# Two-head attention sweeps: the sums of each sweep on VectorE instead of GpSimd, with 14 mixed chunks of 32

**Profile.** The page is one execution under the profiler, slowest core; times in us unless marked ns, Lnnn a source line. Parts: engine busy times, 40 slices in busy tenths (PEclk is TensorE's granted clock), DMA queues, the critical chain, the costliest instruction groups (busy, mean ns, idle before and its releaser), DMA issues. The chain is left out here.

```text
span 1332.9 us, 24944 instructions
## 1 busy us (share of the span) xinstructions
PE 1145.4 (86%) x9291; PEld 741.4 (56%) x9291; DVE 1170.1 (88%) x1397; ACT 864.4 (65%) x1126; POOL 200.4 (15%) x129
## 2 busy tenths in 40 slices
PE   3899999999899999899996382989897989799793
PEld 0344444444344444344442252989897989799793
DVE  5999989989889898698895569999999999999995
ACT  4766566655466565366531156979897989788792
POOL 3920000000000000000000012050505042332500
PEclk9999999999999999899999686999998999899987
DMA  8645455444345454344300043014203410440000
GB/s 272 223 138 175 128 161 170 129 158 134 124 155 175 128 174 144 111 127 159 96 33 2 2 180 138 2 47 176 97 1 112 153 71 1 169 164 2 12 7 17
DMA packets 36999, 148.90 MB, mean 112 GB/s; under 512 B 6645, under 2 KB 11381, under 8 KB 30709
## 3 DMA queue, kind: packets, MB, share of 16 engines
q1 hardware_dynamic: 36856, 147.02, 32.7%
HBM read 111.22 MB, written 35.72 MB: 110 GB/s over the span
## 5 line engine op out<-in xcount | busy, mean ns | idle before, releaser
L1153 PE MATMUL psum<-vals,hmat 128*128 128x165 f16 x4096 | 436.2, 239 | 72.6 <-DVE hmat L1225 41.2
L1156 PE MATMUL psum<-vals,mask 128*128 128x132 f16 x2048 | 427.3, 223 | 0.0
L1153 PEld LDWEIGHTS psum<-vals,hmat 128*128 128x128 f16 x4096 | 322.7, 98 | 79.8 <-DVE hmat L1225 49.3
L560 DVE TENSOR_TENSOR acc<-psum,acc 128x1024 f32<-128x1024 f32 x256 | 313.1, 1223 | 48.7 <-PE psum L319 36.6
L319 PE MATMUL psum<-pick,hparts 128*128 128x512 f16 x1024 | 265.8, 382 | 0.3 <-DVE pick L541 0.2
L256 ACT CAST rest_code<-psum 128x512 f16<-128x512 f32 x256 | 151.2, 591 | 160.8 <-PE psum L338 160.8
L350 PE MATMUL psum<-rest_pick,hparts 128*128 128x512 f16 x1024 | 251.4, 379 | 4.4 <-DVE acc L569 4.4
L248 ACT CAST code<-psum 128x512 f16<-128x512 f32 x256 | 150.3, 587 | 135.6 <-PE psum L304 126.7
L1176 ACT ACTIVATE step<-wh,dbig 128x1024 bf16<-128x1024 f32 x192 | 203.4, 1138 | 37.2 <-DVE hmat L1225 36.4
L1176 ACT ACTIVATE step<-srow,dbig 128x1024 bf16<-128x1024 f32 x192 | 202.5, 1139 | 25.7 <-DVE hmat L1225 19.7
L1156 PEld LDWEIGHTS psum<-vals,mask 128*128 128x128 f16 x2048 | 205.7, 100 | 0.0
(11 more groups left out here) (153 smaller groups left out, 960.5 us busy)
## 6 DMA issues: line engine op xcount, KB each, us to landing
adjs<-in_adj_t SPq DMA_DIRECT2D x128, 512.0 KB, 3.8
mask_t_dram<-mask_t SPq DMA_DIRECT2D x32, 1024.0 KB, 6.7
mask<-mask_t_dram SPq DMA_DIRECT2D x16, 2048.0 KB, 8.4
srow<-s_dram SPq DMA_DIRECT2D x4, 1024.0 KB, 6.0
wh<-s_dram SPq DMA_DIRECT2D x4, 1024.0 KB, 10.6
out_x<-wh SPq DMA_DIRECT2D x4, 512.0 KB, 3.3
last_row<-rest_code SPq DMA_DIRECT2D x64, 1.0 KB, 2.2
xs<-in_x SPq DMA_DIRECT2D x1, 256.0 KB, 3.0
```

The lines of the kernel that those rows point to most:

```text
L560: nc.vector.tensor_tensor(acc_of(u), near_ps[s % 2], acc_of(u), ALU.max).then_inc(maxed, 1)
L1153: nc.tensor.matmul(banks[b][:, k * CH:(k + 1) * CH], m[:, k, b * P:(b + 1) * P], vals[:, c, 2 * a + k, :], start=(c == 0 and k == 0), stop ...
L1156: last = nc.tensor.matmul(banks[b][:, 2 * CH:CO], mask[:, c, b * P:(b + 1) * P], vals[:, c, 2 * a:2 * a + 2, CB:CH], start=False, stop=(c ...
```

**Old kernel.**

| what | value |
|---|---|
| median of 3 runs | 1334.22 us (1334.19 to 1335.5) |
| profiled execution, its own time | 1334.57 us |
| its span | 1332.9 us |
| mean granted TensorE clock | 0.956 |
| busy of the span: TensorE, VectorE, ScalarE, GpSimd | 86%, 88%, 65%, 15% |
| first sums (L1105) of the first and of the seventh sweep start at | 883.8 and 1251.8 us: 61.3 us a sweep |
| L1219 on VectorE, both heads, 128 of them | mean 1308 ns |
| L1222 on VectorE, one head, 128 of them | mean 1453 ns (64) and 1406 ns (64) |
| L1225 on VectorE, one head, 128 of them | mean 883 ns |
| L1176 on ScalarE, 30 in one unbroken stretch | 31.36 us |
| matmuls from 1103 to 1118 us, granted clock 1.00 | 224 in 15.00 us of busy time |

**Reference program.**

```python
h = jnp.maximum(_layernorm(x, axis=-1), 0.0)
x = x + _L0_gnn_ref(h, adj)            # maximum over neighbours
h = jnp.maximum(_layernorm(x, axis=-1), 0.0)
# attention: N = 4096, H = 4, D = 32
Wh = (h @ W).reshape(N, H, D)
e = s_src[:, None, :] + s_dst[None, :, :]
e = jnp.where(e >= 0, e, ALPHA * e)
e = jnp.where(adj[:, :, None] > 0, e, NEG_INF)
attention = jax.nn.softmax(e, axis=1)
h_prime = jnp.einsum('ijh,jhd->ihd', attention, Wh)
return x + jax.nn.elu(h_prime.reshape(N, H * D))
```

**Modification.** GpSimd's program of the attention is gone. `add_up` on VectorE does one of ten operations after every second chunk from chunk 4 to 22; two pairs of operations are fused (L1104 with L1105), the rest is as before. 14 of the 32 chunks are mixed instead of 16. The exponential of ScalarE comes after chunk 24 instead of at the end of the sweep, the two last operations of a group after chunk 28 of the same sweep instead of after chunk 6 of the next.

```diff
@@ -1078,41 +1078,26 @@
         step_ready, hmat_ready, hmat_free, swept, fin_free = (
             sem("step_ready"), sem("hmat_ready"), sem("hmat_free"), sem("swept"), sem("fin_free"))
         cleared = [sem("cleared_by_act"), sem("cleared_by_vec")]
-        den_ready, inv_ready, chain, last_sums = sem("den_ready"), sem("inv_ready"), sem("chain"), sem("last_sums")
-        pool_done = sem("pool_done")
-        quotient_ready, elu_ready = sem("quotient_ready"), sem("elu_ready")
+        summed = sem("summed")
+        elu_ready = sem("elu_ready")
         neg_ready, neg_exp, o_ready, o_out = sem("neg_ready"), sem("neg_exp"), sem("o_ready2"), sem("o_out")
 
+        MIXED = 14
+        mixed_to = [c * MIXED // NC for c in range(NC + 1)]
+
         def both_by_act(c):
-            return c % 2 == 0
+            return mixed_to[c + 1] == mixed_to[c]
 
         def made(s, c):
 
-            return s * (NC + NC // 2) + c + 1 + (c + 1) // 2
-
-        def stepped(s, c, k):
-
-            return s * (NC + NC // 2) + 3 * (c // 2) + (k + 1 if both_by_act(c) else 3)
+            return s * (NC + MIXED) + c + 1 + mixed_to[c + 1]
+
+        def stepped(s, c):
+
+            return s * (2 * NC - MIXED) + 2 * (c + 1) - mixed_to[c + 1]
 
         def blocks_of(t, g):
             return t[:, g * GB:(g + 1) * GB, :]
-
-        def sums(ops, link, g, a):
-            heads = slice(2 * a, 2 * a + 2)
-            low = dsum[:, :, :, 0:C1]
-            for k in range(2):
-                link(ops.tensor_scalar(bsum[:, :, k, :], own_h[:, :, k, 2 * C1:CB], 1.0 / THIRD, None, ALU.mult))
-            link(ops.tensor_tensor(bsum[:], bsum[:], own_h[:, :, :, C1:2 * C1], ALU.add))
-            link(ops.tensor_tensor(dsum[:], own_n, own_h[:, :, :, CB:CH], ALU.subtract))
-            link(ops.tensor_tensor(bsum[:], bsum[:], own_h[:, :, :, 0:C1], ALU.add))
-            link(ops.tensor_tensor(low, low, dsum[:, :, :, C1:CD], ALU.add))
-            link(ops.tensor_tensor(low, low, blocks_of(ratio, g)[:, :, heads].unsqueeze(3).to_broadcast([P, GB, 2, C1]), ALU.mult))
-            link(ops.tensor_tensor(bsum[:], bsum[:], mean[:, heads, :].unsqueeze(1).to_broadcast([P, GB, 2, C1]), ALU.add))
-            link(ops.tensor_tensor(bsum[:], bsum[:], low, ALU.add))
-
-        def quotients(ops, link, a):
-            link(ops.tensor_tensor(o[:, :, 2 * a * D:2 * (a + 1) * D].rearrange("p b (k d) -> p b k d", k=2), bsum[:, :, :, 0:D],
-                                   inv[:].unsqueeze(3).to_broadcast([P, GB, 2, D]), ALU.mult))
 
         def clear_bank(copy, b):
             return copy(own[:, b, :], banks[b][:, 0:CO])
@@ -1183,7 +1168,7 @@
                         clear_bank(nc.scalar.copy, b).then_inc(cleared[0], 1)
 
                 def negative_exp(g):
-                    act.wait_ge(quotient_ready, NP * (g + 1))
+                    act.wait_ge(summed, 10 * NP * (g + 1))
                     nc.scalar.activation(neg, o, ACT.Relu, scale=-1.0).then_inc(neg_ready, 1)
                     act.wait_ge(neg_ready, g + 1)
                     nc.scalar.activation(neg, neg, ACT.Exp, scale=-1.0).then_inc(neg_exp, 1)
@@ -1193,8 +1178,8 @@
                         steps(s, c)
                         if c == 2 and s > 0:
                             clear(s - 1)
-                    if s % NP == 0 and s > 0:
-                        negative_exp(s // NP - 1)
+                        if c == 24 and s % NP == 0 and s > 0:
+                            negative_exp(s // NP - 1)
                 clear(NSW - 1)
                 negative_exp(NIG - 1)
 
@@ -1215,13 +1200,13 @@
                             vec.wait_ge(hmat_free, (NC - 1) * (before // NC) + before % NC + 1)
                     m, st = hmat[n % NHB], step[n % NSB]
                     if both_by_act(c):
-                        vec.wait_ge(step_ready, stepped(s, c, 1))
+                        vec.wait_ge(step_ready, stepped(s, c))
                         nc.vector.tensor_tensor(m[:], st[:], mask[:, c, :].unsqueeze(1).to_broadcast([P, 2, IW]), ALU.min
                                                 ).then_inc(hmat_ready, 1)
                     else:
                         nc.vector.scalar_tensor_tensor(m[:, 0, :], srow[a][:, 0, :], ndcol[:, c, 2 * a:2 * a + 1], mask[:, c, :],
                                                        ALU.is_gt, ALU.mult).then_inc(hmat_ready, 1)
-                        vec.wait_ge(step_ready, stepped(s, c, 1))
+                        vec.wait_ge(step_ready, stepped(s, c))
                         nc.vector.tensor_tensor(m[:, 1, :], st[:, 1, :], mask[:, c, :], ALU.min).then_inc(hmat_ready, 1)
 
                 def clear(s):
@@ -1230,9 +1215,45 @@
                         vec.wait_ge(swept, GB * s + b + 1)
                         clear_bank(nc.vector.tensor_copy, b).then_inc(cleared[1], 1)
 
-                def invert(s):
-                    vec.wait_ge(den_ready, s + 1)
-                    nc.vector.reciprocal(inv[:], bsum[:, :, :, D]).then_inc(inv_ready, 1)
+                PARTS = 10
+
+                def add_up(s, n):
+
+                    g, a = s // NP, s % NP
+                    heads = slice(2 * a, 2 * a + 2)
+                    low = dsum[:, :, :, 0:C1]
+                    if n == 0:
+                        vec.wait_ge(cleared[0], (GB // 2) * (s + 1))
+                        vec.wait_ge(cleared[1], (GB // 2) * (s + 1))
+                    else:
+                        vec.wait_ge(summed, PARTS * s + n)
+                    if n < 2:
+                        ins = nc.vector.scalar_tensor_tensor(bsum[:, :, n, :], own_h[:, :, n, 2 * C1:CB], 1.0 / THIRD,
+                                                             own_h[:, :, n, C1:2 * C1], ALU.mult, ALU.add)
+                    elif n == 2:
+                        ins = nc.vector.tensor_tensor(dsum[:], own_n, own_h[:, :, :, CB:CH], ALU.subtract)
+                    elif n == 3:
+                        ins = nc.vector.tensor_tensor(bsum[:], bsum[:], own_h[:, :, :, 0:C1], ALU.add)
+                        vec.sem_inc(fin_free, 1)
+                    elif n == 4:
+                        ins = nc.vector.tensor_tensor(low, low, dsum[:, :, :, C1:CD], ALU.add)
+                    elif n == 5:
+                        ins = nc.vector.tensor_tensor(low, low, blocks_of(ratio, g)[:, :, heads].unsqueeze(3).to_broadcast(
+                            [P, GB, 2, C1]), ALU.mult)
+                    elif n == 6:
+                        ins = nc.vector.tensor_tensor(bsum[:], bsum[:], mean[:, heads, :].unsqueeze(1).to_broadcast(
+                            [P, GB, 2, C1]), ALU.add)
+                    elif n == 7:
+                        ins = nc.vector.tensor_tensor(bsum[:], bsum[:], low, ALU.add)
+                    elif n == 8:
+                        ins = nc.vector.reciprocal(inv[:], bsum[:, :, :, D])
+                    else:
+                        if a == 0 and g > 0:
+                            vec.wait_ge(o_out, 16 * g)
+                        ins = nc.vector.tensor_tensor(
+                            o[:, :, 2 * a * D:2 * (a + 1) * D].rearrange("p b (k d) -> p b k d", k=2), bsum[:, :, :, 0:D],
+                            inv[:].unsqueeze(3).to_broadcast([P, GB, 2, D]), ALU.mult)
+                    ins.then_inc(summed, 1)
 
                 def output(g):
                     vec.wait_ge(neg_exp, g + 1)
@@ -1240,60 +1261,22 @@
                     vec.wait_ge(elu_ready, g + 1)
                     nc.vector.tensor_tensor(o, o, blocks_of(xs, g), ALU.add).then_inc(o_ready, 1)
 
+                vec.sem_inc(fin_free, 1)
                 for s in range(NSW):
                     for c in range(NC):
                         make(s, c)
-                        if c == 6 and s > NP and s % NP == 1:
-                            output(s // NP - 1)
-                        if c == 1 and s > 0:
-                            clear(s - 1)
-                        if c == 22 and s > 0:
-                            invert(s - 1)
-
-                count = [0]
-
-                def link(ins):
-                    count[0] += 1
-                    ins.then_inc(last_sums, 1)
-                    vec.wait_ge(last_sums, count[0])
-
-                vec.wait_ge(fin_free, NSW)
-                vec.wait_ge(o_ready, NIG - 1)
+                        if s > 0:
+                            if c == 1:
+                                clear(s - 1)
+                            if 4 <= c < 4 + 2 * PARTS and c % 2 == 0:
+                                add_up(s - 1, (c - 4) // 2)
+                            if c == 28 and s % NP == 0:
+                                output(s // NP - 1)
+
                 clear(NSW - 1)
-                for i in range(2):
-                    vec.wait_ge(cleared[i], (GB // 2) * NSW)
-                vec.wait_ge(pool_done, 1)
-                sums(nc.vector, link, NIG - 1, NP - 1)
-                link(nc.vector.reciprocal(inv[:], bsum[:, :, :, D]))
```

(30 more changed lines are left out.)

**Outcome.** The edit saved 2.7% of the run time.

The changed kernel takes 1297.2 us (median of 4, 1296.49 to 1298.08), beside 1334.2 us before: ratio 0.9726, interval 0.9714 to 0.9738.

What follows compares the result with a forecast made beforehand. VectorE, slowed by GpSimd, was taken to set the pace, other bounds near: a sweep of 61.3 - 7.4 + 5.6 - 1.3 = 58.2 us, expected 57.8. Seven sweeps gain 7 x 3.5 = 25 us: 1309 us, range 1299 to 1321.

Steps and rivals of the forecast that it cites:

- GpSimd's work gone: In VectorE's matrix operations: no longer slowed by GpSimd, they give back 7.4 us a sweep.
- sums on VectorE: In sweeps that carry sums: the sums and quotient moved to VectorE add 5.6 us a sweep after overlap.
- 14 mixed chunks instead of 16: In each sweep's chunks: two fewer mixed ones save VectorE 1.3 us in all.
- idle time a little shorter: On VectorE in each sweep: some 2 us idle, a little shorter, so 57.8 us expected where the sum gave 58.2.
- GpSimd, not the transfers, makes the operations slow: In VectorE's matrix operations: 14 in 21 us with GpSimd busy, 22 in 20 us with it silent, whatever the DMA share.
- 59 us by the means: Excess of the three matrix operations' mean over undisturbed times: 128 x (0.10 + 0.16 + 0.20) = 59 us, 7.4 a sweep.
- Puts the sums on VectorE, 6.2 us, 5.6 us with the overlap: One operation of 1.26 us, five of 0.71, quotient about 0.7, two about 0.35: 6.2 us a sweep, 5.6 overlapped.
- Two chunks fewer are mixed, 1.3 us less in all: On VectorE each sweep: each chunk saves 1.27 + 0.68 - 1.21 us less overlap, 1.3 us for both.
- ScalarE's 55 us a sweep: Near bound on ScalarE: 50 steps at 1.045 us, 52.3 us, with clears and exponentials some 55 us.
- 57.8 us a sweep: Expected length of a sweep in the changed kernel, from 61.3 us before; 58.2 us by the sum of terms.
- The way to the other side: Slow VectorE operations have a cause other than GpSimd: nothing given back, 30 us added, 1364 us; chance of slower 0.04.

**Why the prediction had the direction and the mechanism, and its sum was 12 us off.**

The main cause of the outcome is GpSimd's work being gone, and not the other parts of the change. In the kernel before, GpSimd's sums ran beside VectorE's matrix operations for some 19 us of each sweep and made them wait. With GpSimd's sums and quotients left out of the kernel before, and nothing in their place, it took 1275.5 instead of 1333.8 us: 58 us. With operations of the same kind put back on GpSimd beside the changed kernel, in scratch memory and with nothing waiting for them, the time rose from 1297.2 to 1354.5 us: 57 us. The two agree, from either side.

How GpSimd held VectorE up is seen in the kernel before: while one of its instructions ran, VectorE's waited until it was over. A VectorE operation that takes 0.68 us undisturbed took 2.73 us and ended 0.54 us after GpSimd's did.

The change then spends part of this gain. In microseconds against before:

| step | predicted | measured | by which runs |
|---|---|---|---|
| GpSimd's work gone | -52 | -58 | before, and before without that work |
| sums on VectorE | +39 | +19 | that one, and the changed kernel with 16 mixed chunks |
| 14 mixed chunks instead of 16 | -9 | +3, not clear of the intervals | changed kernel with 16, and with 14 |
| idle time a little shorter | -3 | within the above | |
| together | -25 | -37 | |

The measured differences are taken by ratios to the kernel before and rounded; the second one holds the new place of the outputs too, which made 1.3 us when it was undone alone, less than the intervals resolve. The steps missed in both directions, the first two by 6 and 20 us too little gain, the mix by 12 us too much, so that the total was closer than its parts: that is luck.

- "GpSimd, not the transfers, makes the operations slow": right. The means of VectorE's three matrix operations fell from 1308, 1406 to 1453 and 883 ns to 1218, 1278 and 684 ns, with the DMA share over most of a sweep unchanged at 0.34. Nor was it TensorE's granted clock, which was lower in parts of the kernel before: from 1145 to 1160 us it was 0.93, and VectorE, with GpSimd idle, still did 16 operations in 15 us. From 1062 to 1083 us it was 1.00, and VectorE, with GpSimd busy for 17.40 us, did only 15 in 21 us (us; busy us and number of TensorE's matmuls, its weight loads, VectorE, ScalarE, GpSimd; clock; DMA share; GB/s):

```profile
1062.00:1083.00 21.00, 16.26 (x229) 15.30 (x226) 21.00 (x15) 15.32 (x17) 17.40 (x9) 1.00 0.39 152
```

- The size of that gain was put at 59 us by the means, and 58 were measured, but the sum lost some of it: the 59 us were spread over eight sweeps, 7.4 each, and only seven were counted, 52 us. GpSimd works in seven sweeps only. The two output operations of each group, which also ran beside GpSimd, were left out: they fell from 1902 and 1806 to 1220 and 1225 ns, 5 us over four groups. That 59 and 58 agree so closely is partly chance. By the changed kernel's own means the three matrix operations gave back 56 us and the outputs 5, so 61 in all, and 3 of them did not reach the time.
- "Puts the sums on VectorE, 6.2 us, 5.6 us with the overlap", 39 us for seven sweeps: the durations were near (1253, about 702, 686 and 427 ns), the price was not. This is the step that failed most: 39 us were counted for the sums, and they cost 19. It held VectorE's busy time for the time of the kernel after GpSimd was gone, and there VectorE no longer set the pace. With GpSimd's work left out, it took 3.12 us for a pair of chunks, the pace of three ScalarE steps, where it can do 2.93 us. In a stretch of 53 us of that kernel ScalarE was busy for 52.97 and TensorE for 53.00, VectorE for 49.96; which of the first two ends the gain was not separated. With 16 pairs in a sweep VectorE had 3 us to spare (all its work comes to 50.5 us of that kernel's 53.4 us a sweep), 21 us in seven sweeps, and 39 - 21 = 18 us, an estimate beside the measured 19 us. With 14 mixed chunks, where ScalarE has more to do still, leaving the sums out gave only 11 us.
- "Two chunks fewer are mixed, 1.3 us less in all", 9 us in seven sweeps: no such gain came. Each chunk that is not mixed spares VectorE 0.66 us (an estimate from the three durations less their overlap) and costs ScalarE a step of 1.045 us. Put into the kernel before, 14 mixed chunks made it 6 us slower (1340.5 us); taken back to 16 in the changed kernel they made no difference that is clear of the intervals (1294.4 against 1297.2 us), while the lead in the chain of waits passed from ScalarE to VectorE. The prediction had ScalarE's 55 us a sweep and called the bound near, but let the saved VectorE time count in full.
- 57.8 us a sweep: it was 56.6 us. The sweep before was taken as 61.3 us, from six of the seven intervals; all seven give 61.7 us.
- The way to the other side, another cause for the slow operations and 1364 us, did not happen: with GpSimd's work left out the three operations ran at their undisturbed times.

**What to carry to other kernels.**

When two engines' instructions exclude each other, moving work from the blocking one to the blocked one can pay although the blocked one sets the pace: here 39 us of work on VectorE, which cost 19 us of time, took the place of GpSimd's work, which had cost 58 us. Compare the means of an instruction with its shortest duration before pricing anything: the difference, times the count, is the most that the move gives back. Then price added work only against the pace of the next engine, not by the busy engine's own sum, look at every engine that is nearly always busy (here ScalarE and TensorE), and count each gain over the sweeps in which its cause runs.

**What the runs showed of the hardware that was not expected.**

Work that nobody waits for is not free. In one sweep of the changed kernel with GpSimd's scratch operations put back, GpSimd was busy for 17.5 of 63 us, and the sweeps grew by 57 us in all, about 8 us each: nearly half a microsecond lost for each one of GpSimd's recorded time (us; busy us and number of TensorE's matmuls, its weight loads, VectorE, ScalarE, GpSimd; clock; DMA share; GB/s).

```profile
1138.00:1201.00 63.00, 56.47 (x783) 54.34 (x781) 62.18 (x61) 54.54 (x55) 17.47 (x10) 0.97 0.30 112
```

GpSimd's recorded time is partly waiting too. In the kernel before, two of its operations recorded as 1.98 and 1.96 us ended 0.98 and 0.94 us after the VectorE operation under way when they began; the two engines took turns.

Short operations suffer most for their size: one of 427 ns took 2.17 us when it met GpSimd's, as these rows of that kernel show (GpSimd's, then VectorE's).

```profile
1146.26 2.27 POOL L1303 TENSOR_TENSOR pd<-pd 128x1056 f32<-128x1056 f32 x1
```

```profile
1146.65 2.17 DVE L1234 SCALAR_TENSOR_TENSOR bsum<-acc 128x264 f32<-128x264 f32 x1
```

It ended at 1148.82, 0.29 us after GpSimd's instruction did at 1148.53.
